# A new order of steps in a fused convolution and attention pipeline, and a scratch tensor stored in channel blocks

**Profile.** The page is one execution under the profiler, slowest core; times in us unless marked ns, Lnnn a source line. Parts: engine busy times, 40 slices in busy tenths (PEclk is TensorE's granted clock), DMA queues, the critical chain, the costliest instruction groups (busy, mean ns, idle before and its releaser), DMA issues. The chain is left out here.

```text
span 1943.9 us, 46502 instructions
## 1 busy us (share of the span) xinstructions
PE 1711.1 (88%) x17932; PEld 1160.2 (60%) x17932; DVE 1261.2 (65%) x2759; ACT 972.4 (50%) x2581; POOL 312.0 (16%) x429
## 2 busy tenths in 40 slices
PE   1699999999999999999888888998998549999998
PEld 1355555555655556556666666666666337777776
DVE  4677777777566555654234344678778659999994
ACT  0354545445545454545334444455455226776775
POOL 1000000001111111100211211000000025555553
PEclk9899999999999999999889899999999759999998
DMA  3122222226566576646989898556454031221211
GB/s 108 42 67 84 84 84 84 84 84 184 169 186 206 172 222 196 200 128 192 250 220 273 240 250 238 167 138 158 121 140 117 34 144 36 98 72 68 77 43 51
DMA packets 208824, 267.73 MB, mean 138 GB/s; under 512 B 110872, under 2 KB 162208, under 8 KB 208608
## 3 DMA queue, kind: packets, MB, share of 16 engines
q1 hardware_dynamic: 198208, 225.95, 40.4%
q10 hardware_dynamic: 10240, 38.54, 6.2%
q0 software_dynamic: 160, 0.26, 0.1%
HBM read 149.11 MB, written 115.61 MB: 136 GB/s over the span
## 5 line engine op out<-in xcount | busy, mean ns | idle before, releaser
L500 DVE TENSOR_TENSOR vk<-p_vk,mask_vo 128x512 f32<-128x512 f32 x256 | 176.5, 689 | 458.9 <-PE p_vk L393 458.9
L835 POOL COPY q<-qd 98x768 f32<-98x768 f32 x128 | 111.7, 911 | 1055.9 <-DMA qd<-qkv_scratch 799.3
L427 PE MATMUL p_dw<-tw,q 98*64 98x98 f32 x3072 | 194.2, 262 | 71.2 <-ACT agg_out L695 44.2
L668 ACT ACTIVATE half_b<-p_qkv 98x384 f32<-98x384 f32 x256 | 134.0, 523 | 239.4 <-PE p_qkv L352 231.1
L695 ACT ACTIVATE agg_out<-p_dw 128x294 f32<-128x294 f32 x256 | 106.6, 417 | 240.1 <-PE p_dw L427 214.7
L427 PEld LDWEIGHTS p_dw<-tw,q 98*64 98x64 f32 x3072 | 144.8, 140 | 133.9 <-issue 54.9
L453 PE MATMUL p_g<-o,w_proj 128*128 128x392 f32 x512 | 201.9, 518 | 3.4 <-DVE var L556 2.9
L352 PE MATMUL p_qkv<-w_qkv,half_a 128*98 128x384 f32 x512 | 191.8, 498 | 6.7 <-DVE half_a L572 6.7
L352 PE MATMUL p_qkv<-w_qkv,z_odd 128*98 128x384 f32 x512 | 190.3, 494 | 1.8 <-DVE z_odd L572 1.8
L405 PE MATMUL p_out<-vk,qr 128*49 128x136 f32 x2048 | 170.5, 287 | 8.1 <-DVE oN L515 5.0
L712 ACT ACTIVATE o<-p_turn 128x196 f32<-128x196 f32 x256 | 85.2, 333 | 166.4 <-PE p_turn L414 165.5
(11 more groups left out here) (214 smaller groups left out, 3108.8 us busy)
## 6 DMA issues: line engine op xcount, KB each, us to landing
qkv_scratch<-half_b SPq DMA_DIRECT2D x32, 1176.0 KB
qd<-qkv_scratch SPq DMA_DIRECT2D x64, 588.0 KB
agg_scratch<-agg_out ACTq DMA_DIRECT2D x128, 294.0 KB, 5.7
tw<-in_w_toep SPq DMA_DIRECT2D x256, 110.2 KB
half_a<-agg_scratch SPq DMA_DIRECT2D x48, 392.0 KB, 6.6
half_b<-agg_scratch SPq DMA_DIRECT2D x48, 392.0 KB, 6.7
half_a<-in_x SPq DMA_DIRECT2D x16, 784.0 KB, 4.7
x_scratch<-xb SPq DMA_DIRECT2D x16, 784.0 KB, 3.9
```

The source lines that it names most:

```text
L427: mm = pe.matmul(p_dw[NP * cp:NP * cp + NP, PR * s:PR * s + PR], q2[:, U % Q2, DB_CH * cp + 3 * (f % DB_FILLS) + s, :, :].rearrange("r w q ...
L500: v.tensor_tensor(dst[:, :, 0:128].rearrange("p k (c n) -> p k c n", c=HC), src[:, :, 0:2 * D].unsqueeze(2).to_broadcast([128, 4, HC, 2 * D]),
L668: a.activation(raw[:, e, g % 4, :, r], p_qkv[r][0:PR, 0:QKV], ACT.Copy).then_inc(raw_ev, 1)
L835: g.tensor_copy(q2[:, U % Q2, DB_CH * cp:DB_CH * cp + DB_CH, :, :].rearrange("r n w q -> r w n q"), qd[:, :, at:at + DB_CH, :]).then_inc(q ...
```

**Starting point.**

| what | before |
|---|---|
| median of three runs | 1945.72 us |
| the profiled execution, its time | 1945.68 us |
| span of the profile | 1943.9 us |
| TensorE matmul busy | 1711.1 us, 88% |
| VectorE busy | 1261.2 us, 65% |
| ScalarE busy | 972.4 us, 50% |
| GpSimd busy | 312.0 us, 16% |
| mean granted TensorE clock | 0.955 |
| DMA packets | 208,824, of 267.73 MB |

**Computes.**

```python
def _gn(v, G=32, eps=1e-05):
    g = v.reshape(B_, G, C_ // G, H_, W_)
    m = jnp.mean(g, axis=(2, 3, 4), keepdims=True)
    s = jnp.var(g, axis=(2, 3, 4), keepdims=True)
    return ((g - m) / jnp.sqrt(s + eps)).reshape(v.shape)

x = x + conv1x1(_gn(x), w_sub) + b_sub                 # L0: rows of the weight gathered by label

# L1, on z = _gn(x): linear attention, 16 heads of q, k, v and 16 heads of their aggregate
qkv = conv1x1(z, w_qkv)                                # 768 channels
agg = grouped_conv1x1(depthwise_conv5x5(qkv, w_dw), w_pw, groups=48)
qkv = jnp.concatenate([qkv, agg], axis=1).reshape(B, -1, 48, S)
q, k, v = jnp.split(qkv, 3, axis=2)
q, k = relu(q), relu(k)
v = jnp.concatenate([v, jnp.ones_like(v[:, :, :1])], axis=2)
vk = jnp.einsum('bhds,bhes->bhde', v, k)
out = jnp.einsum('bhde,bhes->bhds', vk, q)
out = out[:, :, :-1] / (out[:, :, -1:] + 1e-15)
x = x + batchnorm(conv1x1(out.reshape(B, -1, H, W), w_proj))

x = x + x_gate(_gn(x))                                 # L2: gate from group sums
x = x + attention(_gn(x))                              # L3: 49 x 49 softmax attention
```

**Change tried.** It does three things. The tables place many groups in other slots: VectorE has a new slot `s` at the start of a step, ScalarE's own groups (squares, roots, the residual copy) move from fixed places into a table `A_AT` with slots `s`, `p`, `w` and `z`. Within a step, TensorE issues fill 0 ahead of the k-v product and fill 1 ahead of slot `b`; ScalarE empties q first, then `raw`, then fill 0, and only then v (k and v of the aggregate in the second half). And the scratch tensor of q, k and v is laid out in blocks of 96 channels, so that for each of the 98 rows a load of `qd` reads one run of 8 x 96 x 2 values instead of eight runs of 96 x 2, and a store of `raw` is issued as four, each with runs of 96 x 2 values instead of one with runs of 384 x 2.

```diff
--- before.py
+++ after.py
@@ -309,18 +309,19 @@
             mine = fills.get(g, [])
             return mine[slot] if slot < len(mine) else None
 
-        PE_AT = {(0, "a"): [("stat", 1, 1)], (1, "c"): [("l0", 0, 1)], (2, "a"): [("gate_stat", 0, -2), ("l0", 1, 1)], (2, "b"): [("l0", 2, 1)],
-                 (3, "a"): [("l0", 3, 1)], (5, "c"): [("gate_stat", 1, -2)],
-                 (4, "b"): [("stat", 2, 1)], (4, "c"): [("proj", 0, -1)],
-                 (6, "a"): [("stat", 3, 1), ("stat", 0, 2)], (6, "b"): [("proj", 1, -1)], (6, "c"): [("proj", 2, -1)],
-                 (7, "b"): [("proj", 3, -1)]}
-        V_AT = {(0, "a"): [("proj", 3, -2)], (0, "b"): [("var", 0, 1)], (0, "c"): [("gate_sum", 0, -2)],
-                (2, "c"): [("gate_centre", 0, -2)], (6, "a"): [("gate_var", 0, -2)], (1, "a"): [("scale", 0, 1)],
-                (2, "a"): [("l0", 0, 1)], (2, "b"): [("l0", 1, 1)], (3, "a"): [("l0", 2, 1)],
-                (3, "c"): [("l0", 3, 1), ("sum", 1, 1)], (4, "c"): [("gate_square_sum", 0, -2), ("centre", 1, 1)],
-                (5, "b"): [("proj", 0, -1), ("sum", 0, 2)], (5, "c"): [("square_sum", 1, 1)],
-                (6, "b"): [("var", 1, 1), ("centre", 0, 2)], (6, "c"): [("proj", 1, -1)],
-                (7, "a"): [("scale", 1, 1)], (7, "b"): [("proj", 2, -1)], (7, "c"): [("gate_scale", 0, -2), ("square_sum", 0, 2)]}
+        PE_AT = {(0, "b"): [("stat", 1, 1)], (1, "b"): [("gate_stat", 0, -2)], (2, "b"): [("l0", 0, 1), ("l0", 1, 1)],
+                 (3, "a"): [("l0", 2, 1)], (3, "b"): [("l0", 3, 1)], (4, "b"): [("stat", 2, 1)], (4, "c"): [("proj", 0, -1)],
+                 (6, "a"): [("stat", 3, 1), ("gate_stat", 1, -2)], (6, "b"): [("stat", 0, 2), ("proj", 1, -1)],
+                 (7, "a"): [("proj", 2, -1)], (7, "b"): [("proj", 3, -1)]}
+        V_AT = {(0, "a"): [("proj", 3, -2), ("square_sum", 0, 1), ("gate_sum", 0, -2)], (0, "b"): [("var", 0, 1)],
+                (0, "c"): [("scale", 0, 1)], (2, "c"): [("l0", 0, 1)], (3, "a"): [("l0", 1, 1)], (3, "b"): [("l0", 2, 1)],
+                (4, "a"): [("l0", 3, 1), ("sum", 1, 1)], (4, "b"): [("centre", 1, 1)], (4, "s"): [("gate_centre", 0, -2)],
+                (5, "a"): [("square_sum", 1, 1), ("gate_square_sum", 0, -2)], (5, "c"): [("proj", 0, -1), ("gate_var", 0, -2)],
+                (5, "s"): [("sum", 0, 2)], (6, "a"): [("var", 1, 1)], (6, "b"): [("gate_scale", 0, -2)],
+                (6, "c"): [("centre", 0, 2), ("proj", 1, -1), ("scale", 1, 1)], (7, "b"): [("proj", 2, -1)]}
+
+        A_AT = {(0, "z"): [("root", 0, 1)], (3, "s"): [("residual", 0, 0)], (5, "s"): [("square", 1, 1), ("gate_square", 0, -2)],
+                (6, "p"): [("gate_root", 0, -2)], (6, "z"): [("root", 1, 1)], (7, "w"): [("square", 0, 2)]}
 
         def due(table, g, slot):
 
@@ -473,13 +474,13 @@
             if 0 <= g < GA:
                 pe_qkv(pe, g, 1)
             pe_slot(pe, g, "a")
+            fill(0)
             if 0 <= g - 2 < GT:
                 pe_vk(pe, g - 2)
-            fill(0)
             if 0 <= g - 3 < GT:
                 pe_out(pe, g - 3)
+            fill(1)
             pe_slot(pe, g, "b")
-            fill(1)
             if 0 <= g - 4 < GT:
                 pe_out_turn(pe, g - 4)
             pe_slot(pe, g, "c")
@@ -646,6 +647,7 @@
                     v_group(v, what, n, k)
 
         def v_step(v, g):
+            v_slot(v, g, "s")
             if 0 <= g - 1 < GA:
                 v_k(v, g - 1)
             v_slot(v, g, "a")
@@ -662,7 +664,7 @@
             a.wait_ge(qkv_mm, 2 * g + r + 1)
             if w == 0:
 
-                wait(a, raw_st[e], 16 * (g // UN))
+                wait(a, raw_st[e], 16 * (QKV // QB_CH) * (g // UN))
                 wait(a, k_ok, g - 4)
                 wait(a, q_mm, g - 4)
             a.activation(raw[:, e, g % 4, :, r], p_qkv[r][0:PR, 0:QKV], ACT.Copy).then_inc(raw_ev, 1)
@@ -746,8 +748,21 @@
                 a.activation(xb[:, P % 2, m, :], xa[P % 2][:, m, :], ACT.Identity,
                              bias=W["bn_shift"][:, m:m + 1]).then_inc(xb_ok, 1)
 
+        def a_slot(a, g, slot):
+            for what, k, ahead in A_AT.get((g % UN, slot), ()):
+                n = g // UN + ahead
+                if what in ("gate_square", "gate_root"):
+                    if chunks <= n < NP2:
+                        (a_gate_square(a, n - chunks) if what == "gate_square" else a_gate_root(a, n))
+                elif 0 <= n < chunks:
+                    if what == "square":
+                        a_square(a, n, k)
+                    elif what == "root":
+                        a_root(a, n, k)
+                    else:
+                        a_residual(a, n)
+
         def a_step(a, g):
-            c, u = g // UN, g % UN
 
             def fill(slot):
                 F = fill_in(g, slot)
@@ -757,37 +772,28 @@
             for F in fills.get(g - 1, ()):
                 if F % DB_FILLS == DB_FILLS - 1:
                     a_store_agg(a, F // DB_FILLS)
+            a_slot(a, g, "s")
 
             G = g - 1
+            if 0 <= G < GT:
+                a_q(a, G)
             if 0 <= g < GA:
                 a_raw(a, g, 0)
-            if 0 <= G < GA:
-                a_q(a, G)
             if 0 <= g < GA:
                 a_raw(a, g, 1)
-            if u == 5 and 0 <= c + 1 < chunks:
-                a_square(a, c + 1, 1)
+            a_slot(a, g, "p")
+            fill(0)
             if 0 <= G < GA:
                 a.wait_ge(raw_ev, 2 * G + 2)
                 a_v(a, G, raw[:, G % UN // 4, G % 4, 256:384, :].rearrange("r n q -> r q n"))
             elif GA <= G < GT:
                 a_kv_of_agg(a, G)
-                a_q(a, G)
-            fill(0)
+            a_slot(a, g, "w")
             fill(1)
             if 0 <= g - 4 < GT:
                 a_out(a, g - 4)
             fill(2)
-            if u == 2 and 0 <= c < chunks:
-                a_residual(a, c)
-            if u == 6 and 0 <= c + 2 < chunks:
-                a_square(a, c + 2, 0)
-            if u == 3 and chunks <= c - 2 < NP2:
-                a_gate_square(a, c - 2 - chunks)
-            if u == 6 and chunks <= c - 2 < NP2:
-                a_gate_root(a, c - 2)
-            if u in (0, 6) and 0 <= c + 1 < chunks:
-                a_root(a, c + 1, u // 6)
+            a_slot(a, g, "z")
 
 
         def sp_load_x(sp, n):
@@ -797,7 +803,10 @@
         def sp_store_raw(sp, c, e):
             sp.wait_ge(raw_ev, 16 * c + 8 * e + 8)
             h, w0 = c // (chunks // 2), UN // 2 * (c % (chunks // 2))
-            sp.dma_start(qt[h][:, w0:w0 + UN // 2, QKV * e:QKV * e + QKV, :], raw[:, e, :, :, :]).then_inc(raw_st[e], 16)
+            per = QKV // QB_CH
+            for k in range(per):
+                sp.dma_start(qt[h][:, per * e + k, w0:w0 + UN // 2, :, :],
+                             raw[:, e, :, QB_CH * k:QB_CH * k + QB_CH, :]).then_inc(raw_st[e], 16)
 
         def sp_load_part(sp, P):
             sp.wait_ge(xb_st[P % 2], 16 * min(P // 2, chunks // 2))
@@ -818,11 +827,11 @@
             h, qb = QB // per, QB % per
             if qb == 0 and part == 0:
                 for e in range(2):
-                    sp.wait_ge(raw_st[e], 16 * (chunks // 2) * (h + 1))
+                    sp.wait_ge(raw_st[e], 16 * (QKV // QB_CH) * (chunks // 2) * (h + 1))
             if part == 0:
                 wait(sp, q2_ok, 2 * (QB_FILLS // DB_FILLS) * QB)
             w0, w1 = NP // 2 // QD_PARTS * part, NP // 2 // QD_PARTS * (part + 1)
-            sp.dma_start(qd[:, w0:w1, :, :], qt[h][:, w0:w1, QB_CH * qb:QB_CH * qb + QB_CH, :]).then_inc(qd_in, 16)
+            sp.dma_start(qd[:, w0:w1, :, :], qt[h][:, qb, w0:w1, :, :]).then_inc(qd_in, 16)
 
         def pool_gather(g, U):
 
@@ -858,7 +867,7 @@
                 sp.wait_ge(qr_ok, GA)
                 sp.wait_ge(k_ok, GA)
                 for e in range(2):
-                    sp.wait_ge(raw_st[e], 16 * chunks)
+                    sp.wait_ge(raw_st[e], 16 * (QKV // QB_CH) * chunks)
             else:
                 sp.wait_ge(q_mm, GA + UN * (c - 1))
             sp.dma_start(ag[c % 2][:, m, :].rearrange("p (w n) -> p w n", w=UN),
@@ -1723,7 +1732,7 @@
     f32 = mybir.dt.float32
     z2 = nc.dram_tensor("z2_scratch", (chunks, 128, KT, COLS), f32, kind="Internal").ap()
     xpart = nc.dram_tensor("x1_scratch", (chunks, 128, KT, COLS), f32, kind="Internal").ap()
-    qt = nc.dram_tensor("qkv_scratch", (2, PR, NP // 2, 3 * C, 2), f32, kind="Internal").ap()
+    qt = nc.dram_tensor("qkv_scratch", (2, PR, 3 * C // QB_CH, NP // 2, QB_CH, 2), f32, kind="Internal").ap()
     agg = nc.dram_tensor("agg_scratch", (2, NP, 3 * C, PR), f32, kind="Internal").ap()
     ctx = ExitStack()
     with ctx:
```

**Outcome.** Change in run time: -5.7%.

The changed kernel takes 1833.68 us (median of 4 runs, 1829.31 to 1841.59) against 1945.51 us before: a ratio of 0.9429, with a 95% interval of 0.9396 to 0.9461.

What follows compares the result with a forecast made beforehand. TensorE was taken to bound the changed part. Removing 22 us (bank), 14 (q), 9 (weights and gathered q) and 5 (clock), 50 in all, less 15 of new waits, left 35 off 1945.7: 1911 us, range 1882 to 1941.

Steps and rivals of the forecast that it cites:

- 15 us of new waits: On TensorE: VectorE asks for some results in the step that makes them, ScalarE reaches fill 1 and v later; costs 15 us.
- the feared tie between VectorE and TensorE: VectorE and ScalarE tied so closely that each of 32 passes adds about 2 us on TensorE, 64 us; about 1960 us.
- The wait of 17.4 us for q: Turn matmuls on TensorE wait 17.4 us for the copy of q; doing q first removes 14 us.
- The fill bank: Depthwise matmuls wait 44.2 us for ScalarE to empty their single bank; new ScalarE order and fill spacing remove half, 22 us.
- The clock: Around the crowded middle, fewer gaps could bring TensorE's clock from 0.89 towards 0.98; half counted, 5 us.
- The layout: Around the middle, fills wait 11.6 us for weights and 5.7 for gathered q; blocked scratch removes 9 of 17.3 us.

**Why the prediction was wrong, in its size.**

The forecast was 1911 us with a range of 1882 to 1941 us; the kernel took 1833.7 us against 1945.5. The direction was right. The main cause of the gain is the new order of the work, above all the table that says in which of the eight steps each group is issued: with the new tables alone the kernel took 1882.3 us against 1946.8, with only the order inside a step changed 1899.7, and with all new orders but the old scratch layout 1842.8. TensorE bounded the stage that was changed, and these orders took away most of the short gaps in which it stood for VectorE or ScalarE.

- **The tables were counted only as a cost, and this is the step that failed.** The forecast named three kinds of wait on TensorE's path, for the bank of the fills, for q, and for weights and gathered q, and charged the moved groups 15 us of new waits. It gave them no gain at all, and they made the largest, 64.5 us. In the first stretch of the stage, 400 us without fills, it passed over the waits for the group norm's statistics (9.7 us), for the variance (2.9) and for the copy of the attention output (4.0). VectorE reached the square sum of the second norm only after a `proj` group, a sum of 1.78 us and the division of the attention output, and ScalarE computed the square itself (1.50 us) ahead of that copy; TensorE idled 0.50, 1.24 and 0.41 us around it in one chunk. With the four groups of this one chain moved ahead and nothing else (the square on ScalarE, three groups on VectorE), the kernel took 1907.5 us against 1947.5. The first stretch fell by 22.7 us, as these waits went. The next, with the first half of the fills, fell by 17.6 us in another way: TensorE had no wait for statistics there, but its wait for the fill bank fell from 19.3 to 9.4 us, most likely because ScalarE's square no longer stood ahead of the emptying of the bank; the four groups were not moved one by one. The 15 us of new waits, and the feared tie between VectorE and TensorE, did not turn into time: with the whole change the waits for VectorE come to 1.0 us in the first stretch of the stage and 2.0 us in the last, and TensorE's idle time fell there from 19.7 to 1.1 and from 29.2 to 1.9 us.
- **The wait of 17.4 us for q: right mechanism, and a size that is partly luck.** The forecast counted 14 us for copying q ahead of k and v. With ScalarE's order alone the stretch of the aggregate without fills fell from 300.1 to 286.2 us, 13.9 us. But the waits for q there fell by more, from 19.1 to 0.2 us, and those for VectorE grew from 9.9 to 16.3 us, which the forecast had not counted; that the two together left 13.9 us is luck. The tables took 18.8 us from the same stretch, which the forecast did not have either: with them alone TensorE's waits for VectorE fell from 9.9 to 1.8 us and those for q from 19.1 to 11.9 us.
- **The fill bank: right mechanism in one half of the fills, and too small in all.** The forecast counted 22 us, half of 44.2 us of waits. The order inside a step alone took 24.8 us in the stretch of the first fills and 7.4 us in that of the second. The wait itself fell by less than the forecast counted, from 44.2 to 29.7 us. With the whole change it fell from 19.3 to 4.8 us in the stretch of the first fills, and not at all in that of the second, from 24.9 to 24.6 us: ScalarE stood there for the store of what it had emptied earlier, 24.7 us before and 31.4 after, and 14.8 of the 24.9 and 20.1 of the 24.6 us end right behind such a wait. The rest of the gain is matmul time, which the forecast had not counted beside the wait: in the stretch of the first fills it fell from 415.9 to 403.8 us with the order alone, as the granted clock rose from 0.98 to 1.00 (in one place four matmuls that took 2.77 us behind a wait of 1.63 us took 1.45 us behind one of 0.81). With ScalarE's order alone 19.4 of the 24.8 us were there; that the spacing of the fills on TensorE, which the forecast named beside it, made the rest is not shown.
- **The clock: right idea, wrong place.** The forecast had 5 us back in the crowded middle, where the granted clock was 0.89 over 140 us and 0.91 over the whole stretch of the second fills. There it stayed at 0.91, and the matmul time grew by 4 us. It came back in the three other stretches, where the forecast had looked for nothing: from 0.99, 0.98 and 0.99 to 1.00, 0.99 and 1.00. Matmul time fell there by 9.5, 13.2 and 5.3 us, 28 us in all, with nearly the same matmuls. By my estimate the clock makes about 12 of these 28 us, the missing hundredths times the lengths of the stretches (400.2 x 0.01, 437.3 x 0.02 less 408.2 x 0.01, and 300.1 x 0.01); the rounding of the clock leaves several us of doubt, and what made the other 16 us is not shown.
- **The layout: right size.** The forecast counted 9 us of the 17.3 us in which the fills waited for weights and gathered q. With the layout alone the kernel took 1936.9 us against 1946.8, ratio 0.9949 (0.9921 to 0.9977), and all of it lay in the stretch of the second fills. There the wait for weights fell from 15.7 to 1.0 us and that for gathered q only from 5.7 to 4.4, while the wait for the bank grew from 24.9 to 29.5 us.

The Trainium skill, "DMA: Bandwidth & Descriptors", section Specifications, asks for transfers of at least 512 bytes for line rate. Both layouts keep every run of the scratch's loads and stores above that (768, 3,072 and 6,144 bytes); by that rule the layout should change little, and the measured half per cent agrees.

Taken one by one, the tables gave 64.5 us, the order inside a step 47.1 and the layout 9.9, 121.5 us, against 111.8 us together. The overlap is in the stretch of the first fills, where the tables alone took 17.8 us, the order inside a step 24.8, and both 31.3 us: each alone shortens the same wait for the fill bank, from 19.3 us to 8.1 and to 6.0 (4.8 with the whole change). Which of the moved groups made the 18.8 us in the aggregate's stretch, and how the moves of the first norm and of `proj` share the last 4 us of the first stretch, was not tried. So the gain is traced to the tables, and for 40 of their 64.5 us to one chain of four groups; the rest is open.

**What to carry to other kernels.**

Where one engine is busy 95% of a stretch and walks a fixed order, look for the gap that returns in every round, and follow its releaser back on the releaser's own engine: the late result may be made by an engine that has idle time on average and did something long and not urgent just before. Here it was done twice: VectorE summed for the next norm while TensorE came to need this one's sum, and ScalarE squared while TensorE stood for the fill bank. Moving four such groups of work ahead was worth 2% here, more than the whole new layout of a tensor in memory. And charge a gap on TensorE with its own length plus what the granted clock may lose behind it; a mean clock of 0.98 or 0.99 over a long stretch was a sign of such gaps here, and the matmul time that it costs is part of the prize. Follow a wait one step further, too: in the crowded stretch ScalarE itself stood 24.7 us for a store, and its new order did not shorten TensorE's wait behind it (24.9 us before, 24.6 after).

**What the runs showed of the hardware that was not expected.**

Short gaps were followed by a lower clock, but not each of them. After gaps of 0.50, 1.24 and 0.41 us four matmuls took 1.58 us, and after the same gaps one chunk later 2.98 us, with a granted clock of 0.74 over the 5 us there. With the gaps of this chain moved away, the granted clock over the stretch of the first fills rose from 0.98 to 1.00.

TensorE's matmul busy time is not a fixed amount of work. It fell from 1711.1 to 1686.2 us with the same 17,932 matmuls, while the busy time of the weight loads stayed, 1160.2 and 1160.0 us. The Trainium skill, "Perfetto Trace Analysis", section Identifying the Most-Contended Engine, says that matmul busy share is no good measure of how close a kernel is to its limit, and names the share of weight loads, beside the rate of useful work, to be used instead. This case agrees as far as it goes: the weight loads' share, 60% before and 63% after, changed only by the shorter time, and the matmuls' 88% and 92% also hold matmul time that went away with the gaps.

Weights that wait for a transfer can be held up by another tensor's transfers: only the layout of `qkv_scratch` was changed, and the wait for the weights `tw` fell from 15.7 to 1.0 us. With all new orders it was 11.2 us in the old layout and 2.0 us in the new one.
